# Four fused cross-attention blocks: pick matrices on VectorE, later big loads and clearings, and the one-head layers as two chains of 128 tokens

**Trace summary.** How to read it: one execution, slowest core, us unless ns; L and a number is a source line. 1 busy time by engine, 2 the same in 40 slices (tenths; PEclk the granted TensorE clock), 3 DMA queues, 4 the chain that set the end, 5 groups by cost and what they waited for, 6 DMA issues and landing times.

```text
span 308.2 us, 6143 instructions; the slowest of 8 cores (305.4 to 308.2 us)
## 1 busy us (share of the span) xinstructions
PE 247.3 (80%) x2178; PEld 140.1 (45%) x2178; DVE 174.9 (57%) x492; ACT 168.8 (55%) x289; POOL 51.7 (17%) x123
## 2 busy tenths in 40 slices
PE   0778998998997827777999999977889877859575
PEld 0556664454444524553543344533434565625232
DVE  6486675866772481658666667356273465262431
ACT  5635774466669616025867776846678553402232
POOL 8203413300030120101000002013011110020100
PEclk9999999999999875769999999997899999996879
DMA  6920052000001234000210000201200000000000
GB/s 165 311 100 2 2 155 54 2 2 2 0 3 33 31 102 103 2 0 0 79 29 0 2 2 0 86 18 40 66 2 2 1 2 0 0 0 2 0 0 17
DMA packets 14242, 10.91 MB, mean 35 GB/s; under 512 B 2381, under 2 KB 13831, under 8 KB 14087
## 3 DMA queue, kind: packets, MB, share of 16 engines
q1 hardware_dynamic: 13591, 9.99, 11.6%
q10 hardware_dynamic: 624, 0.54, 0.7%
HBM read 7.41 MB, written 3.12 MB: 34 GB/s over the span
## 4 chain that ended last, share of the span: by engine, by line
PE 48%; DVE 20%; ACT 13%; issue 11%; DMA 4%; POOL 2%; ACTq 1%; POOLq 0%; SPq 0%; DVEq 0%
PE psum L852 8%; DVE mx L1348 8%; PE psum L822 8%; PE psum L784 5%; PE psum L882 3%; PE psum L752 3%; ACT q_stack L1149 3%; DMA q_stack<-q_scratch 3%; ACT E L1161 2%; PE psum L848 2%; PE psum L776 2%; PE psum L996 2%; ACT acc_s L1169 2%; DVE st L1295 2%; DMA q_scratch<-parts 2%
## 5 line engine op out<-in xcount | busy, mean ns | idle before, releaser
L1348 DVE TENSOR_REDUCE mx<-psum 128x2 f32<-128x308 f32 (+5 forms) x176 | 93.4, 583 | 45.0 <-PE psum L780 12.0
L1161 ACT ACTIVATE E<-psum 128x1024 f32<-128x1024 f32 (+1 forms) x72 | 70.1, 976 | 38.4 <-PE psum L822 26.4
L822 PE MATMUL psum<-q_stack,k_stack 114*128 114x256 bf16 (+1 forms) x224 | 35.1, 266 | 3.4 <-ACT E L1161 1.9
L852 PE MATMUL psum<-E,v_self 128*9 128x256 f32 (+1 forms) x448 | 32.9, 366 | 0.6 <-ACT acc_s L1169 0.4
L784 PE MATMUL psum<-k_stack,q_stack 114*128 114x512 bf16 (+3 forms) x96 | 28.7, 326 | 5.4 <-DVE mx L1348 2.3
L1149 ACT COPY q_stack<-psum 2x512 bf16<-2x512 bf16 x48 | 27.5, 572 | 9.4 <-PE psum L801 8.4
L1599 POOL TENSOR_SCALAR nm<-mx 128x8 bf16<-128x8 f32 x24 | 5.8, 240 | 139.6 <-DVE mx L1348 87.5
L822 PEld LDWEIGHTS psum<-q_stack,k_stack 114*128 114x128 bf16 x224 | 19.8, 97 | 17.3 <-issue 7.0
L1587 POOL TENSOR_TENSOR rs<-ve,nhalf 128x2 f32<-128x2 f32 x17 | 12.2, 718 | 43.7 <-DVE ve L1302 43.7
L784 PEld LDWEIGHTS psum<-k_stack,q_stack 114*128 114x128 bf16 x96 | 9.0, 97 | 20.0 <-issue 14.2
L780 PE MATMUL psum<-k_stack,q_stack 114*128 114x256 bf16 x64 | 11.9, 297 | 4.6 <-DVE mx L1348 2.9
(11 more groups left out here) (183 smaller groups left out, 430.3 us busy)
## 6 DMA issues: line engine op xcount, KB each, us to landing
q_stack<-q_scratch SPq DMA_DIRECT2D x10, 192.0 KB, 3.4
wset<-in_weights SPq DMA_DIRECT2D x1, 1664.0 KB, 15.9
bc<-in_bc SPq DMA_DIRECT2D x1, 960.0 KB, 11.2
q_scratch<-parts SPq DMA_DIRECT2D x5, 192.0 KB, 2.3
wset<-in_weights SPq DMA_DIRECT2D x1, 832.0 KB, 9.2
k_stack<-k_scratch SPq DMA_DIRECT2D x4, 192.0 KB, 4.0
q_scratch<-parts SPq DMA_DIRECT2D x5, 128.0 KB, 2.0
k_scratch<-parts SPq DMA_DIRECT2D x2, 192.0 KB, 2.6
```

Source lines behind the costliest of these rows:

```text
L822: mm = pe.matmul(ps[:, j * HT:j * HT + HT - q0], k, q, start=True, stop=not masked)
L852: mm = pe.matmul(o, v, e[:, j, 0:HT - q0], start=first, stop=last, tile_position=(0, KB * j), skip_group_check=True)
L1161: r = act.activation(e[:, :, 0:m], ps.rearrange("p (j t) -> p j t", j=4)[:, :, 0:m], ACT.Exp)
L1348: dve.tensor_reduce(o, src, AX.X, ALU.max).then_inc(frees(job), 1)
```

**Timings so far.**

- time, median of 3 runs: 310.67 us
- the profiled execution: 310.09 us
- its span on the slowest core: 308.2 us
- busy: PE, DVE, ACT, POOL: 80%, 57%, 55%, 17%
- chain that ended last, by engine: PE 48%, DVE 20%, ACT 13%, issue 11%, DMA 4%, POOL 2%
- PE's busy tenths, first five of 40 slices: 0 7 7 8 9
- PE's busy tenths, last seven of 40 slices: 8 7 7 8 5 9 5

**Computes.**

```python
x = L0(x, ctx)   # 16 heads of 8: causal self keys and context keys in one softmax; two layer norms; Gelu MLP
x = L1(x, ctx)   # 16 heads: self-attention, cross-attention, gated MLP, each behind a layer norm
x = L2(x, ctx)   # one head: see below
x = L3(x, ctx)   # one head: softmax(left @ Wq (right @ Wk)^T / sqrt(128)) @ (right @ Wv) + left

def L2(x, y):
    res = x
    x = layernorm(attention_block(x, x, wq_m, ..., g_m, b_m) + res, g_d, b_d)   # layer "m", 512 keys
    res = x
    x = layernorm(attention_block(x, y, wq_c, ..., g_c, b_c) + res, g_d, b_d)   # layer "c", 154 keys
    res = x
    x = gelu(x @ f0_w + f0_b)
    x = gelu(x @ f1_w + f1_b)
    return layernorm(x + res, g_d, b_d)
# attention_block ends in a layernorm of its own: "m" and "c" have two each
```

**Patch.**

- The 12 copies that fill the pick matrices go from ScalarE to VectorE, in two jobs, one for the k side and one for the q side, each with its own clearing and its own semaphore.
- The `later` job of the SP queue (two big weight loads and a broadcast load, 3.4 MB) waits until the small first loads have landed.
- The clearing of the q stacks and one of the "ones" fills on GpSimd come after the second layer norm; some early `v` and `vc` jobs come after the first picks.
- TensorE starts with eight matmuls that nothing reads.
- The table of Gelu is fetched after the turn into the first MLP only if that MLP is ScalarE's next job; for the second MLP it is fetched after the last copy of "c"'s transposed weights, and that of Exp after the last Gelu.
- Every job of the one-head layers becomes two, one per tile of 128 tokens, each with its own PSUM bank and store; `KEPT_BUSY` goes from 14 entries to three per-tile ones.

```diff
@@ plan
-    add(("selz",), None, [("POOL", 2.8)], [])
-    add(("sels",), None, [act(256, 7)], [("selz",)])
-    for key, time, after in ((("k", CAUSAL, 1), 0.9, None), ...
+    for side in (1, 0):
+        add(("selz", side), None, [("POOL", 1.4)], [])
+        add(("sels", side), None, [("DVE", 0.9)], [("selz", side), ("stats", 0, 0) if side else ("hat", 0, 0)])
+    for key, time, after in ((("k", CAUSAL, 1), 0.9, ("hat", 0, 1)), ...
     for i in range(1, 3 * HALVES):
-        add(("qzero", i), None, [("POOL", 1.8)], [("nm", i - 1) if i > 1 else None])
+        add(("qzero", i), None, [("POOL", 1.8)], [("nm", i - 1) if i > 1 else ("hat", 0, 1)])
...
     for a, k in (("m", 6), ("c", 8), ("d", None)):
...
-        add(("Sd", a), "AB", [mm(n, 2), dve(2 * n), act(n, 2, 1), ("ACT", 0.1)], [("qd", a)] + keys)
-        add(("pt", a), "AB", [mm(P, 10 if a == "m" else 5, False), act(1024 if a == "m" else 512)], [("Sd", a)])
-        add(("pv", a), "R", [mm(D, 8 if a == "m" else 4), dve_sb(P, 2), ("DVE", 0.1 + SEM_HOP)], [("pt", a)])
+        for t in range(OT):
+            add(("Sd", a, t), "R", [mm(n), dve(n), act(n, 1, 1), ("ACT", 0.1)], [("qd", a, t)] + keys)
+            add(("pt", a, t), "R", [mm(P, 5 if a == "m" else 2.5, False), act(512 if a == "m" else 256)], [("Sd", a, t)])
+            add(("pv", a, t), "R", [mm(D, 4 if a == "m" else 2), dve_sb(P), ("DVE", 0.1 + SEM_HOP)], [("pt", a, t)])
...
@@ TensorE
-        KEPT_BUSY = {("turn", 8, 0): 11, ("turn", 9, 0): 11, ("turn", 10, 0): 8, ("pv", "m"): 1, ("pt", "c"): 2,
-                     ("pv", "c"): 1, ("Sd", "c"): 1, ("pt", "d"): 2, ("pv", "d"): 1, ("Sd", "d"): 1, ("qd", "c"): 1,
-                     ("qd", "d"): 1, ("h1",): 1, ("h2",): 1}
+        KEPT_BUSY = {("turn", 8, 0): 6, ("turn", 9, 0): 6, ("turn", 10, 0): 4}
...
             pe.wait_ge(consts, 5)
+            for _ in range(8):
+                pe.matmul(bank("B")[:, 0:512].rearrange("p (a t) -> p a t", t=P), identb[:, :],
+                          identb[:, :].unsqueeze(1).to_broadcast([P, 4, P]), start=True, stop=True)
@@ ScalarE
-        TABLE_AFTER = {2: ACT.Gelu, 9: ACT.Gelu, 10: ACT.Exp}
+        TABLE_AFTER = {("pt", "c"): ACT.Gelu, ("h2",): ACT.Exp}
...
-            if k in TABLE_AFTER:
-                act_fetch(act, TABLE_AFTER[k])
+            if k == 2 and ORDER["ACT"][ORDER["ACT"].index(job) + 1] == ("hid", hf):
+                act_fetch(act, ACT.Gelu)
...
-            elif what == "sels":
-                act.wait_ge(picks_cleared, 2)
...
-                            i = act.copy(rows_of[:, term, :, NEG + k:NEG + k + KR - TERMS + 1:TERMS], src)
@@ VectorE
+            elif what == "sels":
+                side = job[1]
+                dve.wait_ge(picks_cleared[side], 1)
...
+                        i = dve.tensor_copy(rows_of[:, term, :, NEG + k:NEG + k + KR - TERMS + 1:TERMS], src)
...
@@ SP
             if what == "later":
+                for there in (w_loaded[0], w_loaded[1], mask_loaded, bc_loaded[0]):
+                    sp.wait_ge(there, 16)
                 load_weights(sp, 2)
```

More of the change, by code:

```diff
@@ L281, in plan, with own_norm @@
         add(("vx", a), "R", [mm(D, 2), dve(D, 2)], [("kx", a)])
[L282 to L286, removed]
+    def own_norm(k, t, src):
+        add(("stats", k, t), None, [dve(P), dve(10, 2), ("DVE", SEM_HOP), ("POOL", 0.72 + SEM_HOP)], [src])
+        add(("hat", k, t), None, [dve_sb(P, 2), ("DVE", SEM_HOP)], [("stats", k, t)])
+        return ("hat", k, t)
@@ L301, in plan @@
[L301 to L311, removed]
+        for t in range(OT):
+            keys = {"m": [("kd", 0), ("kd", 1), ("vd", 0), ("vd", 1), ("own", t)], "c": [("kx", "c"), ("vx", "c")],
+                    "d": [("kx", "d"), ("vx", "d")]}[a]
+            if a != "m":
+                add(("qd", a, t), "R", [mm(P), act(P)], [last[t]])
+            add(("Sd", a, t), "R", [mm(n), dve(n), act(n, 1, 1), ("ACT", 0.1)], [("qd", a, t)] + keys)
+            add(("pt", a, t), "R", [mm(P, 5 if a == "m" else 2.5, False), act(512 if a == "m" else 256)], [("Sd", a, t)])
+            add(("pv", a, t), "R", [mm(D, 4 if a == "m" else 2), dve_sb(P), ("DVE", 0.1 + SEM_HOP)], [("pt", a, t)])
+            if a == "d":
+                add(("store", t), None, [("SP", 0.1)], [("pv", a, t)])
+                continue
+            own_norm(k, t, ("pv", a, t))
+            own_norm(k + 1, t, ("hat", k, t))
+            turn = 8 if a == "m" else 9
+            if a == "m":
+                add(("bias", "c", t), None, [pool(P)], [("hat", k + 1, t)])
+            add(("turn", turn, t), "R", [mm(P, 1.25, False), act(P)], [("hat", k + 1, t)])
+            last[t] = ("turn", turn, t)
+            if a == "c":
+                add(("h1", t), "R", [mm(P), act(P)], [last[t]])
+                add(("h2", t), "R", [mm(D), dve(P), act(P)], [("h1", t)])
+                own_norm(10, t, ("h2", t))
+                add(("turn", 10, t), "R", [mm(P, 1.25, False), act(P)], [("hat", 10, t)])
+                last[t] = ("turn", 10, t)
@@ L701, in pe_turn @@
                 await_taken(pe, ("ffn", 1, hf))
-            src = xo if k in (8, 9, 10) else half(x if k == 7 else tm, hf)
             ps = claim(pe, job)
+            if k in (8, 9, 10):
+                pe.transpose(ps[:, 0:P], xo[:, hf, :], ident[:, :]).then_inc(fills(job), 1)
+                return
+            src = half(x if k == 7 else tm, hf)
             for t in range(TPH):
@@ L745, in pe_pick @@
             n = S if key[0] == "kc" else HT
-            pe.wait_ge(picks_set, 1)
+            side = 0 if key[0] == "q" else 1
+            pe.wait_ge(picks_set[side], 1)
             for ready in (lead_ready, mid_ready, parts_ready):
@@ L751, in pe_pick @@
                 for term in range(3):
-                    mm = pe.matmul(ps[:, i * n:(i + 1) * n], picks[0 if key[0] == "q" else 1][:, term, 2 * g + i, :],
+                    mm = pe.matmul(ps[:, i * n:(i + 1) * n], picks[side][:, term, 2 * g + i, :],
                                    parts[:, o, term, 0:n], start=(term == 0), stop=(term == 2))
@@ L904, in pe_one_head_scores @@
         def pe_one_head_scores(pe, job):
-            a = job[1]
-            await_taken(pe, ("qd", a))
+            _, a, t = job
+            await_taken(pe, ("qd", a, t))
             for key in ([("kd", hf) for hf in range(HALVES)] if a == "m" else [("kx", a)]):
@@ L909, in pe_one_head_scores @@
             ps = claim(pe, job)
[L910 to L913, removed]
+            pe.matmul(ps[:, 0:KEYS[a]], qd[:, own(t)], one_head_keys(a)[:, :], start=True, stop=True)\
+              .then_inc(fills(job), 1)
         def pe_turn_probs(pe, job):
-            a = job[1]
@@ L917, in pe_turn_probs @@
-            pe.wait_ge(tile_weighed, nth[("ACT", ("Sd", a))])
+            _, a, t = job
+            await_taken(pe, ("Sd", a, t))
             ps = claim(pe, job)
[L919 to L926, removed]
+            for kt in range(NT if a == "m" else 2):
+                m = P if a == "m" else (P, SB)[kt]
+                mm = pe.transpose(ps[0:m, kt * P:kt * P + P], probs[:, t, kt * P:kt * P + m], ident[:, :])
@@ L928, in pe_one_head_values @@
+            mm.then_inc(fills(job), 1)
         def pe_one_head_values(pe, job):
-            a = job[1]
-            pe.wait_ge(tile_copied, nth[("ACT", ("pt", a))])
+            _, a, t = job
+            await_taken(pe, ("pt", a, t))
             for key in ([("vd", hf) for hf in range(HALVES)] if a == "m" else [("vx", a)]):
                 await_taken(pe, key)
[L933 to L944, removed]
+            o = claim(pe, job)[:, 0:D]
@@ L945, in pe_one_head_values @@
+            if a == "m":
+                for kt in range(NT):
+                    mm = pe.matmul(o, probs_t[:, t, kt, :], vd[:, kt, :], start=(kt == 0), stop=(kt == NT - 1))
+            else:
+                pe.matmul(o, probs_t[:, t, 0, :], vx_a[a][:, :], start=True, stop=False)
+                mm = pe.matmul(o, probs_t[0:SB, t, 1, :], vx_b[a][:, :], start=False, stop=True)
             mm.then_inc(fills(job), 1)
-        KEPT_BUSY = {("turn", 8, 0): 11, ("turn", 9, 0): 11, ("turn", 10, 0): 8, ("pv", "m"): 1, ("pt", "c"): 2,
-                     ("pv", "c"): 1, ("Sd", "c"): 1, ("pt", "d"): 2, ("pv", "d"): 1, ("Sd", "d"): 1, ("qd", "c"): 1,
-                     ("qd", "d"): 1, ("h1",): 1, ("h2",): 1}
+        KEPT_BUSY = {("turn", 8, 0): 6, ("turn", 9, 0): 6, ("turn", 10, 0): 4}
@@ L1015, in pe_job @@
             elif what == "own":
-                for hf in range(HALVES):
-                    await_taken(pe, ("turn", 7, hf))
+                t = job[1]
+                await_taken(pe, ("turn", 7, t))
                 ps = claim(pe, job)
-                for t in range(OT):
-                    mm = pe.transpose(ps[:, t * D:(t + 1) * D], own_columns(t), ident[:, :])
-                mm.then_inc(fills(job), 1)
+                pe.transpose(ps[:, 0:D], own_columns(t), ident[:, :]).then_inc(fills(job), 1)
```

(110 more changed lines are left out.)

123 lines of the change are left out of this document (42 added, 81 removed).

**Estimate beforehand.** The prediction took both ends to be bound by latency and the middle to run close to TensorE's limit; 310.67 - 3.5 (start) - 7.0 (end) gave 300.2 us, range 295 to 306 us.

**After the run.** The edit saved 1.3% of the run time.

The changed kernel takes 306.77 us (median of 4 runs, 305.16 to 307.91), beside 311.04 us of the kernel before on the same chip. The ratio is 0.9868, with a 95% interval from 0.9834 to 0.9901: faster by 1.3%, some 4 us, where 10.5 us were forecast. Ratios leave out executions in which one die ran slower than the other, so they can differ a little from the quotient of the medians.

What follows compares the result with a forecast made beforehand.

Steps and rivals of the forecast that it cites:

- 3.5 at the start: Kernel start: earlier power and fm complete near 7.2 us instead of 10.84, less VectorE's payback for the copies; 3.5 us.
- 7 in the one-head layers: Kernel end, first one-head scores to last values: two per-tile chains and table fetches off the path save 7 of 41.85 us.
- a middle that would only be shifted: Between the ends, TensorE 80% busy: time won at the start shifts it forward if the job order is no worse.
- the normalised tokens written near 7.2 us: Start: fm complete near 7.2 us instead of 10.84, as the power starts about 1.7 us sooner and its write skips copies.
- one chain of 128 tokens: One-head layers: one tile's chain alone needs about 30 us; the second trails it, colliding on VectorE and TensorE.
- the strongest way to the other side: Last layers and middle: less filler lowers TensorE's clock, reordered lists stall the middle; 313 us, chance 0.06 slower by over 0.5%.

**Why the forecast direction held and its size did not.**

**The main cause of the gain was not in the sum.** The forecast was 10.5 us, 3.5 at the start and 7 in the one-head layers, with a middle that would only be shifted. The measured gain is 1.3%, about 4 us, and the largest part of it comes from one line in the middle: before, ScalarE fetched Gelu's table after the turn into the first MLP although an exponential came next, so that two loads of 1.28 us stood in front of that exponential (at 93.14 and 94.84 us on core 0), and TensorE idled 1.88 us for it. On the eight cores' mean the stretch that holds this MLP, from the last of the eight rounds of the first block's attention (round 7, counted from 0) to the first round of the second block's, fell from 51.39 to 47.19 us. With the line put back into the changed kernel it rose to 50.80 us, and the time from 306.77 to 309.48 us: the ratio to before went from 0.9868 to 0.9959. With the line alone in the kernel before, the stretch fell to 48.03 us, and the time to 309.33 us (ratio 0.9944). So the line is worth 0.6% to 0.9% of the time. The prediction took the middle to run close to TensorE's limit, counted table fetches only in the one-head layers, and so put this line at nothing. That step failed: the page's 80% is an average, and in this stretch TensorE waited for ScalarE. The forecast gave a chance of 0.88 to a gain of over 0.5%; that this came out was luck, since without the line the change is worth 0.4%.

**The start was counted at 3.5 us and gave nothing that lasted.** The prediction had the normalised tokens written near 7.2 us instead of 10.84, because GpSimd's clearing and ScalarE's copies leave their way. They came at 7.19 us on the slowest core and at 8.24 on the mean of the cores. One step further on the whole lead was there: ScalarE started on the first query parts at 10.09 us on the mean instead of 13.65. The step that failed took this lead as the lead of the first score, the first matmul of the attention. That came at 19.12 us on the mean instead of 19.75, and by the fifth of the 24 rounds of attention the kernel was no further than before (57.95 against 57.81 us). On the slowest core, a VectorE cast on that way took 1.80 us instead of 0.28 beside GpSimd's clearings, and the matmuls with the pick matrices lasted from 14.18 to 19.49 us: they ran at half clock, 1.44 to 1.49 us for six against 0.82, and those of the context came last, which before had run while VectorE wrote the query parts. VectorE's copies also slowed five small scalings of GpSimd from 1.43 to 4.20 us, and ScalarE idled 2.65 us for them; with these scalings on ScalarE the first score came at 17.72 us, but the time stayed at 306.81 us. Other work too was only put off: on core 0 TensorE had started 60 matmuls by 20 us before the change, and 52 after it, the eight at its start that nothing reads not counted.

**The end was counted at 7 us and gave 0.8.** The estimate was that one chain of 128 tokens needs about 30 of 41.85 us and the other trails it; the clock was missing from it. The change also cut the filler matmuls from 14 places to three. TensorE then idles while VectorE does the norms, and its granted clock falls: from the first one-head scores to the last values it was 0.84 on every core before and 0.65 to 0.74 after. Two score matmuls for one tile took 0.88 us, where four for both tiles had taken 0.79. With 53 fillers ahead of the turns and ten more between the steps the clock stayed at 0.99 or above, the stretch took 35.52 us instead of 41.08 (41.87 before, so 6.4 us less, near the 7 that were counted), and the whole kernel 304.27 us (ratio 0.9736). The short filler list alone in the kernel before cost 2.4 us of that stretch and 1.1% of the time (ratio 1.0106). The prediction named the falling clock, together with a stalled middle, as the strongest way to the other side; the step that failed was to leave the clock out of the likeliest sum, though the diff showed the cut.

**What stays open.** The two loads move their stretch by 3.4 to 3.6 us both ways, the time by 1.7 us (the line alone in the kernel before) and 2.7 us (the line put back into the change). The time is that of the slowest core, and the half-clock spells fall at different places on different cores; which of them made the difference was not isolated. Of the 4.2 us by which that stretch is shorter after the change, about 2.7 are the loads' own, by the cores that had the same granted clock of 0.85 or 0.86 (49.1 to 49.6 us with the loads, 46.3 to 47.1 without); whether the loads also brought about the lower clock of the other cores before, 0.77 on four of them, is not shown. The kernel before was not run with the longer filler list, so what the two chains are worth at full clock is unknown; with the short list on both sides they were worth 3.2 us. Nor were the pick copies on VectorE, the later loads and the new job order run alone.

**What to carry to other kernels.**

Read every table load of ScalarE in its timeline and see what stands in front of it and behind it: a fetch ahead of need is lost if another function's job comes in between, and here it made two loads more. When one step is split into two chains with small matmuls, look at the granted clock before the arithmetic: filler that fits into the gaps of TensorE was worth 5.6 us here, the split itself 3.2 with little filler. And follow a lead at the start to the first place where another engine must also be ready; an earlier operand is no earlier result.

**What the runs showed of the hardware.**

The half-clock level in a latency-bound stretch cost more than expected: two chains with little filler took 41.08 us, with filler 35.52. The granted clock was 0.99 or above with it (its upper level, 2.4 GHz), where the slowest core had 0.61 and 0.53 without (mostly the lower one, 1.2 GHz).

VectorE and GpSimd can hold each other up for longer than the held operation lasts. Five scalings of GpSimd that took 1.43 us before took 4.20 beside VectorE's bf16 copies; on core 0 of the same execution, where they ran ahead of the copies, they took 1.34, and a power of 0.7 us that met the copies there took 2.98. A VectorE cast of 0.28 us took 1.80 beside two clearings of GpSimd, ending at 13.46 us, 0.14 after the second of them. Not every operation waits: the two additions ahead of that cast took 0.42 and 0.48 us beside the first clearing, as they did before without one. The Trainium skill, page "SBUF — State Buffer", section "SBUF: two separate sides", says that these two engines share a port pair under an exclusive lock: GpSimd, or a VectorE operation that uses two ports or has two SBUF inputs (this one only against a GpSimd operation that reads SBUF), holds it for a whole instruction, and the other blocks. The trace agrees with the waits of 4.20 and 1.80 us; in which mode the copies and the cast ran, its rows do not say.

A table load showed in the rows as its 1.28 us and nothing more: the exponential behind the load at 94.84 us started at 96.13, 0.01 us after the load's end. The Trainium skill, page "ScalarE: Activation LUTs", section "What ACT_TABLE_LOAD costs", gives about 1283 ns for the load and 1380 ns for a drain, 2.66 us for each switch. The first figure agrees; the drain does not show here, and the two loads moved the exponential by (96.13 - 87.88) - (92.70 - 87.39) = 2.94 us against the start of round 7 (GpSimd's first step of that round, at 87.88 us before and 87.39 after on core 0), not by twice 2.66.
